# A weight's rounding split between ScalarE and GpSimd, and the work between first attention and first feed-forward stage spread over the attention's last turns

## The chip, the cores and the metric

One NeuronCore of a Trainium2 chip runs the whole program. The metric is the device time of one execution in microseconds, the median of several runs; lower is better.

## What is computed

x has shape (8, 512, 512) and goes through four residual layers, each on a normalised x: `x = x + xattn0(ln(x))`, `x = x + ffn0(ln(x))`, `x = x + xattn1(ln(x))`, `x = x + ffn1(ln(x))`. The attentions read 77 context rows of 384 in 16 heads. The change touches the end of xattn0 and the start of ffn0, which is

```python
def _bitlinear(x, w_latent):
    scale = clip(mean(abs(w_latent), axis=1, keepdims=True), 1e-05, None)
    tern = clip(round(w_latent / scale), -1.0, 1.0)
    return x @ (tern * scale).T          # value of the straight-through form
h = _bitlinear(x, w_fc) + gate * (x @ v.T @ fast_b.T @ u.T)   # w_fc (2048, 512)
r = maximum(h, 0.0)
return _bitlinear(r * r, w_proj)                              # w_proj (512, 2048)
```

So before ffn0 can run, its weights must be loaded, the mean size of each row taken, each element divided, rounded to -1, 0 or 1, and the result turned (transposed), since TensorE needs the contracted dimension on the partitions. The small factors u, fast_b and v are multiplied and scaled beside that, and a bound on h gives a common scale.

## The kernel before, in words

Each engine has one program in a fixed order; semaphores tie them together, and a `meet` (every engine drains and waits for all others) separates the stages. x stays on chip.

xattn0 runs as ten turns `it` of -1 to 8, each of eight units `n`. A unit has scores `S` of the current sequence (line 844), the transposes of the exponentials `T` of the unit before (855), the products with values `PV` of the unit before that (868), and transposes `o` of the output three units back (878); every second unit also a projection `wo` with its add to x (887 on TensorE, 1067 on VectorE). What else a turn holds are the products of the next sequence, so the last sequence's turn (`it` = 7) has none and the turn behind it (`it` = 8) only drains: T, PV and o of units six and seven and three projections. For each unit VectorE adds the mask and takes maxima (998, 1003), GpSimd subtracts them (1119), ScalarE takes the exponential (950), VectorE sums (1008); a transposed tile is split into a high half by ScalarE (955, and 939 for o) and a low half by VectorE (1015, 1058), and VectorE divides (1032). All engines walk these lists in the same order.

w_fc is loaded by `sync_early` (line 1211) as soon as the attention's last weight product is done, since it lies over the attention's weights. After a meet follows `prepare_ffn0`: small loads and w_proj (1219, 1220); sums of absolute values by ScalarE (1225, 1232) and VectorE (1311); u's small products on TensorE (1258, 1263); maxima over partitions by GpSimd (1251, 1253); scales; VectorE's w_fc passes (1339 multiplies and rounds by adding a large constant, 1343 and 1344 make it ternary); u split into three bf16 parts (1356 to 1365); w_proj rounded by ScalarE (1237) and made ternary by VectorE (1370, 1371); transposes (1278, 1287) evicted by ScalarE (1241, 1246); scales spread over partitions (1293, 1383). After another meet `ffn0` begins with the first sequence's statistics (614), GpSimd's reciprocal root (634, 636), normalising (668), transposes (1416), their two halves (1462, 1488), and the first product (1426).

## Time and profile before

| | us |
|---|---|
| median of 3 runs | 2205.01 (2204.03 to 2206.09) |
| the profiled execution | 2204.9 |
| its span, first to last instruction | 2203.1 |
| busy in the span: TensorE, VectorE, ScalarE, GpSimd | 1940.0, 1589.2, 1066.3, 566.2 |
| last add of the first attention ends | 644.55 |
| preparation of ffn0 ends | 715.73 |
| first product of ffn0 starts | 729.07 |

Times are us from the span's start. A busy share is a mean over stages of different kinds, so a stage is read by its own stretch; idle time of an engine costs something only if another engine then waits for it. A duration of TensorE depends on its granted clock, given as a share of full speed (PEclk). In the rows PE is TensorE, PEld its weight loads, DVE VectorE, ACT ScalarE, POOL GpSimd.

### The profile page before, as it was taken

How to read it: one execution, taken by the hardware profiler on the slowest of the kernel's cores; microseconds unless marked ns; L12 is line 12 of the kernel's file. 1: busy time of each engine (PE TensorE's matmuls, PEld its weight loads, DVE VectorE, ACT ScalarE, POOL GpSimd, SP SyncE). 2: the span in 40 equal slices, each digit the busy share in tenths (PEclk: the TensorE clock that was granted, in tenths of full speed). 3: DMA queues.
4: the chain of work that ended last, by engine and by line, in shares of the span. 5: the costliest groups of instructions: out<-in, count | busy, mean ns of one | idle time of the engine just before them, and what ended most of it. 6: DMA issues, size and time to landing. Idle time of an engine off the chain costs nothing.

```text
span 2203.1 us, 34587 instructions
## 1 busy us (share of the span) xinstructions
PE 1940.0 (88%) x13758; PEld 1113.1 (51%) x13758; DVE 1589.2 (72%) x2493; ACT 1066.3 (48%) x1477; POOL 566.2 (26%) x532
## 2 busy tenths in 40 slices
PE   6799999999984799999999939999996278989897
PEld 4566666666653344444444416676664134444443
DVE  6777877777748644455443368889887589999997
ACT  3644444444325432234322235555554488778872
POOL 1522222222200011000110002222221016666665
PEclk9899999999985899999999969999998599999998
DMA  5210000000220100000000030000001000000011
GB/s 195 77 39 1 1 1 1 1 2 1 77 80 0 48 0 0 0 0 0 0 0 0 1 135 2 1 1 1 2 1 39 0 1 1 20 20 20 20 39 39
DMA packets 22679, 47.99 MB, mean 22 GB/s; under 512 B 4480, under 2 KB 4608, under 8 KB 21504
## 3 DMA queue, kind: packets, MB, share of 16 engines
q1 hardware_dynamic: 22544, 46.10, 5.8%
q8 instruction: 96, 1.57, 0.3%
q14 instruction: 39, 0.32, 0.1%
HBM read 37.71 MB, written 8.39 MB: 21 GB/s over the span
## 4 chain that ended last, share of the span: by engine, by line
PE 67%; DVE 23%; ACT 4%; issue 4%; POOL 1%; DMA 1%; POOLq 0%; ACTq 0%; SPq 0%; DVEq 0%
PE psum L887 11%; PE psum L1448 10%; PE psum L803 10%; PE psum L1434 10%; PE psum L855 4%; PE psum L844 4%; PE psum L868 3%; DVE work_mem L2010 3%; DVE w_mem L2018 3%; PE psum L826 2%; DVE work_mem L2001 2%; PE psum L1888 2%; PE psum L878 2%; PE psum L814 1%; PE psum L1876 1%
## 5 line engine op out<-in xcount | busy, mean ns | idle before, releaser
L1119 POOL TENSOR_TENSOR work_mem<-work_mem 128x616 f32<-128x616 f32 x128 | 155.6, 1215 | 569.7 <-DVE work_mem L1003 569.7
L1876 PE MATMUL psum<-w_mem 128*128 128x512 f16 x1024 | 248.1, 389 | 40.8 <-DVE work_mem L2010 39.2
L803 PE MATMUL psum<-work_mem,w_mem 128*128 128x512 f16 x1152 | 262.7, 381 | 3.7 <-DVE work_mem L1040 1.6
L887 PE MATMUL psum<-w_mem,work_mem 128*128 128x512 f16 x1152 | 261.7, 382 | 2.8 <-DVE work_mem L1058 2.8
L1448 PE MATMUL psum<-w_mem,work_mem 128*128 128x512 f16 x1024 | 231.9, 389 | 17.1 <-DVE work_mem L1509 17.1
L1434 PE MATMUL psum<-work_mem,w_mem 128*128 128x512 f16 x1024 | 241.9, 379 | 0.0
L955 ACT ACTIVATE work_mem<-psum 77x1024 f16<-77x1024 f32 x128 | 130.3, 1018 | 128.3 <-PE psum L855 127.8
L2125 POOL TENSOR_TENSOR work_mem<-work_mem,ctxT 128x512 f32<-128x512 f32 x120 | 182.3, 1549 | 27.9 <-DVE ctxT L2051 15.0
L1876 PEld LDWEIGHTS psum<-w_mem 128*128 128x128 f16 x1024 | 98.4, 99 | 169.9 <-DVE work_mem L2010 54.6
L887 PEld LDWEIGHTS psum<-w_mem,work_mem 128*128 128x128 f16 x1152 | 111.9, 98 | 127.9 <-DVE work_mem L1058 3.3
L803 PEld LDWEIGHTS psum<-work_mem,w_mem 128*128 128x128 f16 x1152 | 110.8, 98 | 126.1 <-issue 4.2
L1448 PEld LDWEIGHTS psum<-w_mem,work_mem 128*128 128x128 f16 x1024 | 101.6, 100 | 143.0 <-DVE work_mem L1509 15.8
L950 ACT ACTIVATE work_mem<-work_mem,consts 128x616 f32<-128x616 f32 x128 | 103.0, 805 | 139.1 <-POOL work_mem L1119 138.4
L1015 DVE TENSOR_TENSOR work_mem<-psum,work_mem 77x1024 f16<-77x1024 f32 x128 | 153.5, 1199 | 22.5 <-ACT work_mem L955 22.0
L1517 DVE TENSOR_TENSOR work_mem<-psum,w_mem 128x512 f32<-128x512 f32 x32 | 22.1, 692 | 197.8 <-PE psum L1448 197.8
L1434 PEld LDWEIGHTS psum<-work_mem,w_mem 128*128 128x128 f16 x1024 | 100.2, 98 | 120.3
L1534 POOL TENSOR_TENSOR x_sb<-x_sb,work_mem 128x512 f32 (+1 forms) x32 | 40.5, 1265 | 442.7 <-DVE work_mem L1517 442.7
L855 PE MATMUL psum<-id,work_mem 128*77 128x128 f32 x1024 | 135.7, 276 | 12.0 <-DVE work_mem L1015 7.8
L1473 ACT ACTIVATE work_mem<-psum,consts 128x512 f32<-128x512 f32 x128 | 88.0, 687 | 100.7 <-PE psum L1438 100.7
L1888 PE MATMUL psum<-w_mem,work_mem 128*128 128x512 f16 x512 | 133.1, 389 | 2.9 <-DVE work_mem L2064 2.9
L855 PEld LDWEIGHTS psum<-id,work_mem 128*77 128x77 f32 x1024 | 119.3, 149 | 28.5 <-DVE work_mem L1015 15.5
L926 ACT ACTIVATE work_mem<-psum,consts 128x512 f16<-128x512 f32 x96 | 65.5, 684 | 139.7 <-PE psum L803 139.5
(285 smaller groups left out, 3551.5 us busy)
## 6 DMA issues: line engine op xcount, KB each, us to landing
x_sb<-in_x SPq DMA_DIRECT2D x8, 1024.0 KB, 7.7
out_x<-x_sb SPq DMA_DIRECT2D x8, 1024.0 KB, 4.3
w_mem<-in_w_fc SPq DMA_DIRECT2D x1, 4096.0 KB, 14.8
work_mem<-in_w_proj SPq DMA_DIRECT2D x1, 4096.0 KB, 13.9
work_mem<-in_w2T SPq DMA_DIRECT2D x4, 1024.0 KB, 10.5
x_sb<-in_L_wkv SPq DMA_DIRECT2D x2, 1536.0 KB, 14.1
w_mem<-in_w1T SPq DMA_DIRECT2D x3, 1024.0 KB, 7.1
x_sb<-in_L_wq SPq DMA_DIRECT2D x1, 2048.0 KB, 7.7
```

The lines of the kernel that those rows point to most:

```text
L803: last = pe.matmul(psum[:, bank(p), :], wq[:, wi, k, j * P:(j + 1) * P], xT[:, xi, k, :], start=(n == 0), stop=(n == 3 * KC - 1))
L855: last = pe.transpose(psum[0:NKEY, 2 + h // 4, (h % 4) * P:(h % 4 + 1) * P], e[:, g0 % 2, h, :], id32[:])
L887: last = pe.matmul(psum[:, bank(p), :], oT[:, t % 2, oi, c, :], wo[:, wi, c, :], start=(n == 0), stop=(n == 3 * OC - 1))
L950: act.activation(e[:, g0 % 2], e[:, g0 % 2], ACT.Exp, scale=w["sc_exp"]).then_inc(sexp, 1)
L955: act.activation(eT[0:NKEY, g0 % 2, 0].rearrange("p h n -> p (h n)"), psum[0:NKEY, 2:4, :].rearrange("p a n -> p (a n)"), ACT.Copy).then_i ...
L1015: dve.tensor_tensor(eT[0:NKEY, g0 % 2, 1].rearrange("p h n -> p (h n)"), psum[0:NKEY, 2:4, :].rearrange("p a n -> p (a n)"), eT[0:NKEY, g0 ...
L1119: pool.tensor_tensor(e[:, g0 % 2], e[:, g0 % 2], mx[:, g0 % 2].unsqueeze(2).to_broadcast([P, 8, NKEY]), ALU.subtract).then_inc(less, 1)
L1434: pe.matmul(bank, w["fcT"][:, n % KC, m * P:(m + 1) * P], xT[:, n // KC, n % KC, :], start=(n == 0), stop=False)
L1448: last = pe.matmul(psum[:, 6 + t % 2, :], h[:, i, m, t * P:(t + 1) * P], w["projT"][:, m, :], start=(m == 0 and i == 0), stop=(m == MH - 1 ...
L1876: last = pe.matmul(psum[:, g % FB, :], w["w1"][:, n % KC, m * P:(m + 1) * P], xT[:, b % 2, n // KC, n % KC, :], start=(n == 0), stop=(n == ...
L1888: last = pe.matmul(to, z16[:, (b * MH + m) % ZR, t * P:(t + 1) * P, 0], w["w2"][:, m, :], start=False, stop=(m == MH - 1))
L2125: pool.tensor_tensor(z[:, (b * MH + r) % ZR, :], y[:, (b * MH + r) % YR, :], s_b, ALU.mult).then_inc(scaled, 1)
```

## The change

`prepare_ffn0` no longer stands between two meets: the meet ahead of it is gone, and its work is handed to the attention as `last_turn`, functions that each engine calls at places of the last two turns. Tables (`ACT_WORK`, `DVE_WORK`) say after which unit what is done: the sums of w_fc after units two to seven of the last turn, its rounding, the ternary passes and w_proj's sums in the draining turn. Of w_fc's sixteen row blocks ScalarE now sums all, rounds the first eight itself (after the first unit of the draining turn), and GpSimd rounds the other eight after its last subtraction, with a `tensor_scalar` that multiplies by the row's factor and adds the constant. VectorE makes each half ternary (`fc ternary 0`, `fc ternary 1`). Maxima over partitions go through TensorE (a transpose, a reduction, a one-column product) instead of GpSimd. u is prepared per row on 256 elements instead of 2048 and turned by TensorE. To let the loads come early, the attention's buffers are laid out by even and odd sequences; w_proj is loaded over the even ones once sequence six is done. What is left, the sixteen groups of eight transposes, their evictions (even groups VectorE, odd groups ScalarE), w_proj's ternary passes and the first sequence's statistics and normalising, follows the attention without a meet; one meet then opens ffn0. Core of the diff:

```diff
+        free_at, last_turn = {}, {}
...
-            kbd = s.cut([2, 2, OC, HPG, NKEY], F16)
-            v = s.cut([2, 2, NH, OW], F16)
-            q = s.cut([2, 2, OC, SEQ], F16)
-            xT = s.cut([2, KC, SEQ], F16)
+            odd = s.at
+            q1, kbd1, v1 = s.cut([2, OC, SEQ], F16), s.cut([2, OC, HPG, NKEY], F16), s.cut([2, NH, OW], F16)
+            even = s.at
+            q0, xT = s.cut([2, OC, SEQ], F16), s.cut([2, KC, SEQ], F16)
+            kbd0, v0 = s.cut([2, OC, HPG, NKEY], F16), s.cut([2, NH, OW], F16)
+            q, kbd, v = (q0, q1), (kbd0, kbd1), (v0, v1)
...
+                    elif L == 0 and b == NSEQ - 1:
+                        last_turn["tensor"](pe, u)
...
+                        elif L == 0 and it >= NSEQ - 1:
+                            last_turn["scalar"](act, it - NSEQ + 1, n)
...
+                        if L == 0 and it >= NSEQ - 1:
+                            last_turn["vector"](dve, it - NSEQ + 1, n)
...
+                if L == 0:
+                    last_turn["gpsimd"](pool)
+                    last_turn["rstd"](pool)
...
+            ACT_WORK = {(0, 2): [('fc sums', (0, 1, 2))], (0, 3): [('fc sums', (3, 4, 5))], (0, 4): [('fc sums', (6, 7)), ('gate', ())], (0, 5): [('fc sums', (8, 9, 10))], (0, 6): [('fc sums', (11, 12, 13))], (0, 7): [('fc sums', (14, 15))], (1, 0): [('fc rounded', (0, 1, 2, 3, 4, 5, 6, 7))], (1, 1): [('proj sums', (0,))], (1, 2): [('proj sums', (1, 2))], (1, 3): [('proj sums', (3,))], (1, 4): [('proj rounded', (0, 1))], (1, 5): [('proj rounded', (2, 3))]}
+            DVE_WORK = {(0, 6): ['fc scales 0'], (0, 7): ['fc scales 1'], (1, 1): ['fc ternary 0'], (1, 2): ['bound'], (1, 3): ['fc ternary 1'], (1, 4): ['proj scales', 'u', 'v'], (1, 5): ['statistics']}
+            BOUNDARY_WORK = {2: ['bound', 'normalise'], 3: ['proj 0'], 5: ['proj 1'], 7: ['proj 2'], 9: ['proj 3']}
+            U_AT, BOUND_AT, U_STORE_AT = 3, 1, 4
...
+            ACT_GROUPS = (1, 3, 5, 7, 9, 11, 13, 15)
...
             def sync_early(sp):
-
                 sp.wait_ge(att_sems["f_full"], att_last[0])
-                sp.dma_start(raw_fc, d["w_fc"].rearrange("(m p) n -> p m n", p=P)).then_inc(got_fc, 16)
-
-            ahead["ffn0"] = sync_early
-
-            def sync(sp):
                 for dst, src in ((uT[0:RANK], d["uT"]), (fb[0:RANK], d["fb"]),
                                  (vT, d["vT"].rearrange("(k p) n -> p k n", p=P)),
-                                 (gate, d["gate"].to_broadcast([P, 1])), (sel, d["sel"])):
+                                 (gate, d["gate"].to_broadcast([P, 1]))):
                     sp.dma_start(dst, src).then_inc(got, 16)
+                for i in range(2):
+                    m = slice(i * HALF, (i + 1) * HALF)
+                    sp.dma_start(raw_fc[:, m, :], d["w_fc"].rearrange("(m p) n -> p m n", p=P)[:, m, :])\
+                        .then_inc(got_fc[i], 16)
+                sp.wait_ge(att_sems["pv_full"], (NSEQ - 1) * 2 * NT)
                 sp.dma_start(raw_pj, d["w_proj"].rearrange("(m p) n -> p m n", p=P)).then_inc(got_pj, 16)
 
+            ahead["ffn0"] = sync_early
+
...
+            def in_last_scores(pe, u):
+                def turn(column, done):
+                    pe.transpose(psum[0:1, 0, free:free + P], column, id32[:]).then_inc(done, 1)
+
+                def to_all(value, done):
+                    pe.matmul(psum[:, 0, free:free + 1], ones[0:1, :], value[0:1, :], start=True, stop=True)\
+                        .then_inc(done, 1)
+
+                if u == 1:
+                    pe.wait_ge(top, 1)
+                    turn(rowmax_v, top_turned)
+                elif u == 2:
+                    pe.wait_ge(top_max, 1)
+                    to_all(top_v, top_spread)
+                elif u == 3:
+                    pe.wait_ge(got, 16 * 4)
+                    for m in range(MH):
+                        c = free + m % HALF * RANK
+                        last = pe.matmul(psum[:, m // HALF, c:c + RANK], uT[0:RANK, m * P:(m + 1) * P], fb[0:RANK],
+                                         start=True, stop=True)
+                    last.then_inc(small_mm, 1)
+
+            def scalar_in_last_turn(act, it, n):
+                def sums_of_fc(rows):
+                    for h in range(1 + rows[-1] // HALF):
+                        act.wait_ge(got_fc[h], 16)
+                    for m in rows:
+                        act.activation(junk[:, 0:DM], raw_fc[:, m, :], ACT.Abs, accum_out=sums[:, m:m + 1])\
+                            .then_inc(summed, 1)
+                        act.wait_ge(summed, m + 1)
+
+                def round_fc(rows):
+                    act.wait_ge(fc_scaled, 1 + rows[-1] // HALF)
+                    for m in rows:
+                        act.activation(raw_fc[:, m, :], raw_fc[:, m, :], ACT.Identity, bias=roundc,
+                                       scale=rscale[:, m:m + 1]).then_inc(fc_rounded, 1)
+
...
+            def vector_in_last_scores(dve, u):
+                if u == 1:
+                    dve.wait_ge(top_turned, 1)
+                    dve.tensor_reduce(top_v[0:1], psum[0:1, 0, free:free + P], AX_X, ALU.max).then_inc(top_max, 1)
+                elif u == 2:
+                    dve.wait_ge(top_spread, 1)
+                    step(dve, dve.tensor_copy(av, psum[:, 0, free:free + 1]))
+                elif u == 3:
+                    dve.wait_ge(small_mm, 1)
+                    for h in range(2):
+                        m = slice(h * HALF, (h + 1) * HALF)
+                        u_fb = psum[:, h, free:free + P].rearrange("p (m r) -> p m r", r=RANK)
+                        dve.tensor_reduce(bsum[:, m], u_fb, AX_X, ALU.add, apply_absolute_value=True)
+                        step(dve, dve.tensor_copy(u_keep[:, m, :], u_fb))
+
+            def vector_work(dve, what):
...
+                def ternary(raw, nat, done):
+                    step(dve, dve.tensor_scalar(nat, raw, ROUND, 1.0, ALU.subtract, ALU.min))
+                    dve.tensor_scalar(nat, nat, -1.0, None, ALU.max).then_inc(done, 1)
+
+                def ternary_fc(h):
+                    dve.wait_ge((fc_rounded, fc_rounded_pool)[h], HALF)
+                    m = slice(h * HALF, (h + 1) * HALF)
+                    ternary(raw_fc[:, m, :].rearrange("p m n -> p (m n)"),
+                            nat_fc[:, m, :].rearrange("p m n -> p (m n)"), fc_ready)
+
+                def parts_of_u():
+                    dve.wait_ge(fc_scaled, 2)
+                    step(dve, dve.tensor_scalar(gr, rscale[:, 0:MH], gav, None, ALU.mult))
+                    dve.wait_ge(fc_ready, 2)
+                    step(dve, dve.tensor_tensor(un, u_keep, gr.unsqueeze(2).to_broadcast([P, MH, RANK]), ALU.mult))
...
+            def gpsimd_after_last_turn(pool):
+                pool.wait_ge(fc_scaled, 2)
+                for m in range(HALF, MH):
+                    pool.tensor_scalar(raw_fc[:, m, :], raw_fc[:, m, :], rscale[:, m:m + 1], ROUND, ALU.mult, ALU.add)\
+                        .then_inc(fc_rounded_pool, 1)
+
...
+            def tensor(pe):
+                for done, n in (("s_free", units), ("t_free", units), ("pv_free", units), ("f_free", items)):
+                    pe.wait_ge(att_sems[done], n)
+                for g, (kind, i) in enumerate(GROUPS):
+                    if g == U_AT:
+                        pe.wait_ge(parts_ready, 1)
+                        for m in range(MH):
+                            last = pe.transpose(psum[:, m // 4, m % 4 * P:(m % 4 + 1) * P],
+                                                parts_u[:, m].rearrange("p x y r -> p (x y r)"), id32[:])
+                        last.then_inc(u_turned, 1)
+                    if g == BOUND_AT:
+                        pe.wait_ge(top, 2)
+                        pe.transpose(psum[0:1, 4, 0:P], bmax, id32[:]).then_inc(top_turned, 1)
+                    if g == BOUND_AT + 1:
+                        pe.wait_ge(top_max, 2)
+                        pe.matmul(psum[:, 4, 0:1], ones[0:1, :], top_b[0:1, :], start=True, stop=True)                            .then_inc(top_spread, 1)
+                    pe.wait_ge(*((fc_ready, 1 + i // (HALF // 2)) if kind == "fc" else (pj_ready, i // 2 + 1)))
+                    if g >= 3:
+                        pe.wait_ge(stored[g - 3 in ACT_GROUPS],
+                                   1 + sum((x in ACT_GROUPS) == (g - 3 in ACT_GROUPS) for x in range(g - 3)))
+                    to = bank16(5 + g % 3)
+                    for j in range(8):
+                        if kind == "fc":
+                            m, k = 2 * i + j // KC, j % KC
+                            piece = nat_fc[:, m, k * P:(k + 1) * P]
+                        else:
+                            m, c = 8 * (i % 2) + j, i // 2
+                            piece = nat_pj[c][:, m * P:(m + 1) * P]
+                        last = pe.transpose(to[:, j, :], piece, id16[:])
+                    last.then_inc(turned, 1)
+                pe.wait_ge(diag_done, KC)
...
-            def gpsimd(pool):
-                pool.wait_ge(v_top, 1)
-                pool.partition_all_reduce(av, rav, P, RMAX).then_inc(v_all, 1)
-                pool.wait_ge(b_top, 1)
-                pool.partition_all_reduce(btop, bmax, P, RMAX).then_inc(b_all, 1)
...
-                for m in range(MH):
-                    ins = dve.tensor_scalar(raw_fc[:, m, :], raw_fc[:, m, :], rscale[:, m:m + 1], ROUND, ALU.mult,
-                                            ALU.add)
-                step(ins)
-                fl = nat_fc.rearrange("p m n -> p (m n)")
-                step(dve.tensor_scalar(fl, raw_fc.rearrange("p m n -> p (m n)"), ROUND, 1.0, ALU.subtract, ALU.min))
-                dve.tensor_scalar(fl, fl, -1.0, None, ALU.max).then_inc(fc_ready, 1)
...
+                def ternary_proj(m):
+                    dve.wait_ge(pj_rounded, m + 1)
+                    step(dve, dve.tensor_scalar(nat_pj[m], raw_pj[:, m, :], ROUND, 1.0, ALU.subtract, ALU.min))
+                    dve.tensor_scalar(nat_pj[m], nat_pj[m], -1.0, None, ALU.max).then_inc(pj_ready, 1)
...
+                for g in range(len(GROUPS)):
+                    for what in BOUNDARY_WORK.get(g, ()):
+                        if what == "bound":
+                            scales_of_bound()
+                        elif what in ("proj 0", "proj 1", "proj 2", "proj 3"):
+                            ternary_proj(int(what[-1]))
+                        else:
+                            vector_work(dve, what)
+                    if g not in ACT_GROUPS:
+                        dve.wait_ge(turned, g + 1)
+                        dve.tensor_copy(place(g), turned_group(g)).then_inc(stored_dve, 1)
+                dve.wait_ge(spread, 1)
+                dve.tensor_copy(out_scale, psum[:, 4, :])
+
...
-                norm.statistics(dve, 0)
-                for t in range(NT):
-                    norm.normalise(dve, 0, t)
                 store_x_lo(0, 0)
...
+            last_turn["statistics"] = lambda dve: norm.statistics(dve, 0)
+            last_turn["rstd"] = lambda pool: norm.rstds(pool, 0)
+            last_turn["normalise"] = first_x
...
         beside_att0 = len(parts["sync"])
-        meet()
         w1 = prepare_ffn0()
```

On ScalarE at the end of the attention (L939, now L948, splits o; L1225 and L1285 are sums of w_fc, L1232 and L1298 of w_proj, L1292 and L1305 the roundings), before:

```order
L939 ACTIVATE work_mem<-psum 128x512
L955 ACTIVATE work_mem<-psum 77x1024
L939 ACTIVATE work_mem<-psum 128x512 x3
L1225 ACTIVATE w_mem,work_mem<-w_mem 128x512 x10
L1229 ACTIVATE work_mem<-work_mem 128x1
L1232 ACTIVATE w_mem,work_mem<-work_mem 128x2048 x4
L1237 ACTIVATE work_mem<-work_mem,consts 128x2048 x4
```

and now:

```order
L1285 ACTIVATE work_mem<-w_mem 128x512 x2
L964 ACTIVATE work_mem<-psum 77x1024
L948 ACTIVATE work_mem<-psum 128x512
L1292 ACTIVATE w_mem<-w_mem,consts,work_mem 128x512 x8
L948 ACTIVATE work_mem<-psum 128x512
L1298 ACTIVATE work_mem<-work_mem 128x2048
L948 ACTIVATE work_mem<-psum 128x512
L1298 ACTIVATE work_mem<-work_mem 128x2048 x3
L1305 ACTIVATE work_mem<-work_mem,consts 128x2048 x4
```

Eight roundings and a sum of w_proj now stand between the three last splits of o, which stood in one row.

On VectorE at the same place (L1032/L1045 divides, L1058/L1071 low half of o, L1067/L1080 add to x, L1351 and L1352 the ternary passes of half of w_fc), before:

```order
L1032 TENSOR_TENSOR work_mem<-psum,work_mem 128x512
L1058 TENSOR_TENSOR work_mem<-psum,work_mem 128x512
L1067 SCALAR_TENSOR_TENSOR x_sb<-psum,work_mem,x_sb 128x512
L1058 TENSOR_TENSOR work_mem<-psum,work_mem 128x512
L1067 SCALAR_TENSOR_TENSOR x_sb<-psum,work_mem,x_sb 128x512
L1304 MEMSET consts 128x1
```

and now:

```order
L1045 TENSOR_TENSOR work_mem<-psum,work_mem 128x512
L1071 TENSOR_TENSOR work_mem<-psum,work_mem 128x512
L1351 TENSOR_SCALAR work_mem<-w_mem 128x4096
L1352 TENSOR_SCALAR work_mem<-work_mem 128x4096
L1080 SCALAR_TENSOR_TENSOR x_sb<-psum,work_mem,x_sb 128x512
L1071 TENSOR_TENSOR work_mem<-psum,work_mem 128x512
L1380 TENSOR_TENSOR work_mem<-work_mem 128x1
L1381 SCALAR_TENSOR_TENSOR work_mem<-work_mem 128x16
L1383 TENSOR_REDUCE work_mem<-work_mem 128x1
L1351 TENSOR_SCALAR work_mem<-w_mem 128x4096
L1352 TENSOR_SCALAR work_mem<-work_mem 128x4096
L1080 SCALAR_TENSOR_TENSOR x_sb<-psum,work_mem,x_sb 128x512
```

The two halves of w_fc's ternary passes moved ahead of the last two adds to x, the second behind GpSimd's roundings.

On GpSimd after its last subtraction (L1119, now L1134) and bias adds (L1124, now L1139), before:

```order
L1124 TENSOR_TENSOR x_sb<-x_sb,work_mem 128x512
L1119 TENSOR_TENSOR work_mem<-work_mem 128x616 x4
L1251 ISA
L1251 ISA work_mem<-work_mem 128x1
L1253 ISA work_mem<-work_mem 128x1
L634 ISA
```

and now:

```order
L1139 TENSOR_TENSOR x_sb<-x_sb,work_mem 128x512
L1134 TENSOR_TENSOR work_mem<-work_mem 128x616 x4
L1419 TENSOR_SCALAR w_mem<-w_mem,work_mem 128x512 x8
L634 TENSOR_TENSOR work_mem<-work_mem,epsilon 128x4
L636 TENSOR_TENSOR work_mem<-work_mem,neghalf 128x4
```

The two maxima over partitions left this engine, and eight roundings took their place.

## Rows read from the trace of the kernel before

**Rows 1.** By stretch: length, busy PE, PEld, DVE, ACT, POOL (count), PEclk, DMA share.

```profile
571.80:605.00 33.20, 32.42 (x352) 23.52 (x351) 27.30 (x40) 12.37 (x17) 11.00 (x9) 1.00 0.36 128
605.00:620.00 15.00, 13.11 (x134) 9.35 (x131) 11.56 (x18) 5.02 (x7) 2.43 (x2) 0.89 0.01 2
620.00:644.55 24.55, 20.13 (x144) 10.73 (x142) 10.98 (x17) 4.38 (x7) 1.22 (x1) 1.00 0.00 1
644.55:715.73 71.18, 36.71 (x208) 27.59 (x208) 50.47 (x81) 39.70 (x57) 0.73 (x2) 0.57 0.17 62
715.73:729.07 13.34, 3.91 (x16) 3.15 (x17) 7.34 (x18) 2.17 (x4) 1.26 (x2) 0.62 0.54 197
```

**Rows 2.** Timeline, the boundary's ends: start, duration, engine, line, operation, [idle before <- releaser].

```profile
643.80 0.75 DVE L1067 SCALAR_TENSOR_TENSOR x_sb<-psum,work_mem,x_sb 128x512 f32<-128x512 f32 x1 [5.45 <-PE psum L887]
...
715.04 0.69 DVE L1383 COPY w_mem<-psum 128x512 f32<-128x512 f32 x1 [7.02 <-PE psum L1293]
...
715.88 2.47 DVE L614 BATCH_NORM_STATS2 work_mem<-x_sb 128x6 f32<-128x512 f32 x4
...
720.99 1.94 PE L1416 MATMUL psum<-id,work_mem 128*128 128x128 f32 x8 [5.99 <-DVE work_mem L668]
...
729.07 2.31 PE L1426 MATMUL psum<-work_mem,w_mem 128*128 128x512 f16 x5 [2.09 <-DVE work_mem L1488]
```

**Rows 3.** The chain of waits within the preparation: start, us, what.

```profile
649.13 6.97 PE psum L1258 x32
...
683.27 2.19 DVE work_mem L1356
...
699.25 4.44 DVE work_mem L1370
703.72 2.31 DVE work_mem L1371
```

**Rows 4.** Timeline, second unit of the last sequence's turn.

```profile
579.81 0.96 PE L844 MATMUL psum<-work_mem 128*128 128x154 f16 x12
...
580.64 0.69 DVE L1058 TENSOR_TENSOR work_mem<-psum,work_mem 128x512 f16<-128x512 f32 x1 [0.41 <-ACT work_mem L939]
```

**Rows 5.** Groups by line and shape, ScalarE, whole span: busy us, mean ns | idle before.

```profile
L664 ACT ACTIVATE work_mem<-x_sb,work_mem 128x512 f32<-128x512 f32 x64 | 50.0, 805 | 16.0 <-POOL work_mem L658 15.8
...
L1237 ACT ACTIVATE work_mem<-work_mem,consts 128x2048 f32<-128x2048 f32 x4 | 8.1, 2083 | 13.6 <-DVE work_mem L1347 13.6
L1246 ACT ACTIVATE w_mem<-psum 128x1024 f16<-128x1024 f16 x8 | 7.6, 1025 | 6.2 <-PE psum L1287 6.2
...
L1225 ACT ACTIVATE w_mem<-w_mem 128x512 bf16<-128x512 f32 x10 | 6.3, 629 | 7.3 <-DVEq L2157 7.0
```

**Rows 6.** The page's DMA issues: queue, count, size of each, us to landing.

```profile
w_mem<-in_w_fc SPq DMA_DIRECT2D x1, 4096.0 KB, 14.8
```

**Rows 7.** Timeline, the last sequence's seventh unit and the draining turn.

```profile
611.28 6.28 PE L887 MATMUL psum<-w_mem,work_mem 128*128 128x512 f16 x24
...
620.10 1.22 POOL L1119 TENSOR_TENSOR work_mem<-work_mem 128x616 f32<-128x616 f32 x1 [7.72 <-DVE work_mem L1003]
...
629.75 0.60 ACT L939 ACTIVATE work_mem<-psum 128x512 f16<-128x512 f32 x1 [5.33 <-PE psum L878]
...
638.41 5.35 PE L887 MATMUL psum<-w_mem,work_mem 128*128 128x512 f16 x24 [1.41 <-DVE work_mem L1058]
```

**Rows 8.** Groups by line and shape: an add on GpSimd, a rounding on VectorE.

```profile
L1124 POOL TENSOR_TENSOR x_sb<-x_sb,work_mem 128x512 f32<-128x512 f32 x32 | 40.6, 1267 | 0.0
...
L1339 DVE TENSOR_SCALAR w_mem<-w_mem,work_mem 128x512 f32<-128x512 f32 x16 | 6.4, 476 | 0.0
```

**Rows 9.** Timeline of VectorE and GpSimd in the attention's second turn.

```profile
91.52 1.21 POOL L1119 TENSOR_TENSOR work_mem<-work_mem 128x616 f32<-128x616 f32 x1 [3.17 <-DVE work_mem L1003]
...
91.61 1.14 DVE L409 TENSOR_TENSOR consts<-consts 128x1 f32<-128x1 f32 x1
...
94.22 0.16 DVE L1161 TENSOR_TENSOR work_mem<-work_mem 128x4 f32<-128x4 f32 x1
```

367 lines of the change are left out of this document (183 added, 184 removed).

## The prediction

> **What bounds the kernel now.** I read the stretches around the boundary first [rows 1]. In the last two stretches of the first attention TensorE is the engine that does not rest: 32.42 of 33.20 us busy, then 20.13 of 24.55. Between 644.55 and 715.73, 71.18 us, nobody is full: TensorE 36.71, VectorE 50.47, ScalarE 39.70, GpSimd 0.73. The reader is to see there a stage in which the engines wait for each other in turn. Its ends come from the timeline [rows 2]: the attention's last add to x ends at 643.80 + 0.75 = 644.55, the preparation's last copy at 715.04 + 0.69 = 715.73, then the first feed-forward normalises its first sequence and its first product (line 1426) starts at 729.07. The chain of waits in the stage [rows 3] is one thread through all engines: 16 small float32 products on TensorE (6.97), which start only after a load, then VectorE's u arithmetic (ten pieces from 683.27 to 699.25), then its 4.44 and 2.31 us passes over w_proj, then transposes. So the stage is a latency chain of 71.18 + 13.34 = 84.5 us, while ScalarE (12.37 of 33.20 busy) and GpSimd were half empty before it [rows 1].
>
> **What the change does to the attention.** Everything is worked out for the profiled execution, 2204.9 us (span 2203.1), beside a median of 2205.01; 0.1 us apart, so no correction. The last sequence's turn and the empty turn behind it now carry extra work. On TensorE three pieces stand ahead of scores. At the second unit it waits for VectorE's row maximum, which is queued behind the lower half at line 1058: 580.64 + 0.69 = 581.33 [rows 4], plus a memset and a 64-element reduction (0.3 together, an estimate from the 0.69 of 512 elements) and a 1-row transpose (0.2), so scores that began at 579.81 begin at about 581.9: +2.1. At the third unit a one-column product, +0.2. At the fourth the 16 products u x fast_b: the same 32 passes took 6.97 us [rows 3] in a stage whose mean granted clock was 0.57 [rows 1]; at the 1.00 of this stretch that is 6.97 x 0.57 = 4.0, with 6.97 as the other end. Together **+6.3**, since TensorE has no gap here to absorb it. Queued behind each of these waits are this unit's scores, and behind them VectorE's subtraction, GpSimd and the exponential.
> VectorE's own additions there (about 1.7 for v's arithmetic, 1.6 to read the 16 products, 1.0 for scales) lie in its 33.20 - 27.30 = 5.9 us of idle time [rows 1], beside TensorE's projections. ScalarE's 16 sums of w_fc cost 0.629 each [rows 5] and 0.2 for reading the accumulator (an estimate), 13.3 in all, spread over six units; ScalarE idles 33.20 - 12.37 = 20.8 in the first of these stretches alone [rows 1]: nothing. If that cover were gone, 13.3. w_fc takes 14.8 us to land [rows 6], w_proj is of the same size; the one is issued after the last query product as before, now behind four small loads, the other some 10 us later, and their first readers come 20 and 50 us after that: nothing.
>
> In the empty turn ScalarE rounds eight rows of w_fc between two splits of the output. Before, it split o at 629.75 [rows 7]; now 629.75 + 6.3 + 0.6 = 636.65, then eight roundings at 0.805 [rows 5] end at 643.1, the next split at 643.7, VectorE's lower half at 644.4. Then VectorE makes half of w_fc ternary, (4.44 + 2.31) / 2 = 3.4 [rows 3], 647.8, an add 0.75, the last lower half 0.69: 649.2. Only then can the last projection start on TensorE, which began at 638.41 [rows 7]: **+10.8** in all, the attention's last add ends at about 655.4.
>
> **GpSimd's share.** Its last subtraction was at 620.10 + 1.22 [rows 7], now 627.6; VectorE's scales, which it waits for, come after ScalarE's last two sums, about 631. VectorE asks for its eight rows after the last lower half and the bound's three small steps, at about 649.8, so the eight may last 18.8 us, 2.35 each, and as VectorE would wait for the last projection until 654.6 anyway, 2.5 each cost nothing. No row shows a one-input instruction with two scalar operations on GpSimd. Adding two 128x512 tensors takes it 1.267 [rows 8]; VectorE does this very step in 6.4 / 16 = 0.40 a row [rows 8]. Between 0.40 and, if each of the two operations were such a pass, 2.53 a row, I take 1.27, nearest in engine and size: 10.1 in all, hidden at either end but for a trifle. On VectorE's thread the eight rows would be 3.2 us of path.
> [...]
> There is a row against free use of both: a VectorE instruction on 128x4 elements of two SBUF inputs took 0.16, but one of a single element 1.14 while GpSimd subtracted, and ended with it, at 92.75 and 92.73 [rows 9]. Between 631 and 641 VectorE reads PSUM or one tensor; its first ternary pass comes after. So one such wait at most, 0 to 1.5, taken as 0.
> The Trainium skill (SBUF — State Buffer, section "Who interferes with whom") calls this an exclusive lock, held for a whole instruction, that a two-port VectorE pass meets too; by it the ternary passes would wait if the roundings ran past 645, and the sum would be 1.5 us higher.
>
> **The boundary.** From the last add VectorE has one queue: w_proj's scales 0.35; u's parts, some eleven steps of 256 elements at about 0.4 (half of line 1383's 0.69 for 512 [rows 2] plus the start), less overlap, 4.0; v 0.5; statistics 2.47 [rows 2] and 0.5. Then eight evictions of 1024 elements: ScalarE takes 1.02 for one [rows 5]; VectorE did 512 float32 in 0.69, so between 0.69 (two halves at once) and 1.2; I take 1.2, nearest to one element at a time: 9.6. Bound and its scales with two small round trips through TensorE, 2.9; normalising four tiles, 1.9; w_proj in four pieces, 4.44 + 2.31 = 6.75 [rows 3]; the last transposes and the spread, 1.5; the copy 0.7. The sum is **31.2**: 655.4 to 686.6. ScalarE's four w_proj roundings, 8.1 [rows 5], start with the scales and end near 664, before the first piece is asked for at about 671. TensorE's groups (8 transposes) are shorter than VectorE's pair of eviction and piece.
> After the meeting the first transposes start at once: statistics and normalising are done, so of 13.34 us remain 729.07 - 720.99 = 8.1 [rows 2], plus 0.1. First product at 694.8 instead of 729.07: **34.3 us earlier**. What follows is untouched. 2204.9 - 34.3 = 2170.6, I say 2170.5.
>
> **Rivals.**
> Clock. After TensorE's pauses of the 605 to 620 stretch (13.11 busy of 15.00) the mean granted clock was 0.89 [rows 1], and the projection at 611.28 took 6.28 where the last one took 5.35 [rows 7]. The last projection now starts after a longer pause, as may two others: +0.9 each, or, at the lower level (1.2 GHz) throughout, +5 each. Against it: the next stretch, 20.13 busy of 24.55, kept 1.00 [rows 1]. Three wholly slow ones would give 2185.
> GpSimd slow, and slower than before. The eight roundings stand ahead of the last add and of everything else in VectorE's queue; from 2.5 us each, each further us costs 8. At 6.8 the gain is gone, at 7.4 the kernel is 0.2% slower: 2210 for 7.4. For it: 1.27 already is three times VectorE's price, and no row has this instruction. Against: its subtraction of 128x616 took 1.22 [rows 7]. At 4 us it would be 2170.5 + 12 = 2182.5.
> The extra work does not hide. If ScalarE's sums lay on the thread of exponentials, 13.3 more: 2184. Against: its idle time.
> Better than thought: evictions at 0.69 (-4.1) and 45 neighbouring VectorE instructions that overlap by some 0.08 (-3.6): 2163.
>
> **How the numbers follow.** The mechanism with its sizes 0.78; slow clock or unhidden sums beyond the range 0.07; GpSimd between 4.2 and 6.8 us 0.05; GpSimd beyond 0.03; the gain cancelled within 0.2% 0.02; better than the low end 0.05. Range: low 2161 (the better case with the small products at 3.5 instead of 4.0 and shorter u steps), high 2184 (sum + 3 for the products at 6.97, + 5 for one slow projection, + 4 for GpSimd at 3 instead of 2.5, + 1.5 for the lock). About 0.2% (4.4 us) is what a measurement of this kernel tells from no change. Faster 0.95, same 0.02, slower 0.03.
>
> **What would show it.** Right: the last add to x near 655; GpSimd's eight rows ended before VectorE's second w_fc pass; from the last add to the last copy near 31 us with VectorE nearly full; first feed-forward product near 695. Wrong: VectorE waiting for GpSimd ahead of its second w_fc pass; TensorE's clock low from 610 on; scores waiting for exponentials behind ScalarE's sums; or later stages that differ from before.

## The result and the profile after

The changed kernel takes **2172.42 us** (median; 2167.98 to 2176.50) beside 2205.55 (2204.03 to 2207.24) of the kernel before: a ratio of 0.9849, 95% interval 0.9821 to 0.9877, 33.1 us less. The forecast was 2170.5, worked out as 34.3 less than the profiled 2204.9. The profiled execution is one of the shorter ones, 2167.98 with a span of 2165.8.

Stretches of the kernel after, columns as in [rows 1]: the draining turn to the last add to x, the boundary, and from its last copy to the first feed-forward product.

```profile
620.00:660.11 40.11, 32.00 (x212) 17.19 (x209) 24.44 (x37) 24.17 (x37) 7.79 (x10) 0.87 0.00 1
660.11:686.44 26.33, 14.24 (x155) 13.04 (x155) 23.61 (x57) 17.57 (x13) 1.22 (x2) 0.81 0.00 1
686.44:692.95 6.51, 2.19 (x16) 1.73 (x17) 2.58 (x4) 2.17 (x4) 0.00 (x0) 0.86 0.78 266
```

The 71.18 us of preparation in [rows 1] are now 26.33, and VectorE is busy for 23.61 of them: what was a thread through all engines is one engine's queue. The 13.34 us behind it are 6.51.

The timeline of the kernel after in the last sequence's turn, TensorE: start, duration, engine, line, [idle before <- releaser].

```profile
583.54 0.27 PE L1260 MATMUL psum<-id,work_mem 128*1 128x128 f32 x1 [1.65 <-DVE work_mem L1404]
...
595.03 3.74 PE L1276 MATMUL psum<-work_mem,w_mem 16*128 16x16 f32 x32
598.70 1.56 PE L853 MATMUL psum<-work_mem 128*128 128x154 f16 x12
600.06 1.91 PE L864 MATMUL psum<-id,work_mem 128*77 128x128 f32 x8
```

The first row is v's maximum, which waits 1.65 us for VectorE; the second is the sixteen small products, 3.74 us. Behind them scores take 1.56 and transposes 1.91 us, where the same lines take 0.96 and 1.04 behind the products of the other units: over these 3.27 us (598.70 to 601.97) the granted clock was 0.53.

The same view of the draining turn, for GpSimd, ScalarE, VectorE and TensorE in that order:

```profile
632.15 5.36 POOL L1419 TENSOR_SCALAR w_mem<-w_mem,work_mem 128x512 f32<-128x512 f32 x8 [3.24 <-DVE work_mem L1348]
...
639.38 5.74 ACT L1292 ACTIVATE w_mem<-w_mem,consts,work_mem 128x512 f32<-128x512 f32 x8
645.02 0.58 ACT L948 ACTIVATE work_mem<-psum 128x512 f16<-128x512 f32 x1
...
645.63 0.69 DVE L1071 TENSOR_TENSOR work_mem<-psum,work_mem 128x512 f16<-128x512 f32 x1 [4.82 <-ACT work_mem L948]
646.24 2.28 DVE L1351 TENSOR_SCALAR work_mem<-w_mem 128x4096 f16<-128x4096 f32 x1
...
651.50 2.28 DVE L1351 TENSOR_SCALAR work_mem<-w_mem 128x4096 f16<-128x4096 f32 x1
653.81 1.23 DVE L1352 TENSOR_SCALAR work_mem<-work_mem 128x4096 f16<-128x4096 f16 x1
659.36 0.75 DVE L1080 SCALAR_TENSOR_TENSOR x_sb<-psum,work_mem,x_sb 128x512 f32<-128x512 f32 x1 [4.32 <-PE psum L896]
...
651.10 8.22 PE L896 MATMUL psum<-w_mem,work_mem 128*128 128x512 f16 x24 [4.97 <-DVE work_mem L1071]
```

GpSimd's eight rows take 5.36 us, 0.67 each, and end at 637.51. VectorE asks for them at 651.50, 14 us later. What VectorE does wait for is ScalarE: 4.82 us ahead of 645.63, for a split that stands behind ScalarE's own eight roundings (5.74 us from 639.38). After its two ternary passes VectorE waits again, 4.32 us ahead of 659.36, for the last projection, which takes 8.22 us at a granted clock of 0.64 (651.10 to 659.32) instead of the 5.35 of [rows 7].

The boundary's end in the same view, answering to [rows 2]: the last copy, the first transposes, the first product.

```profile
685.75 0.69 DVE L1516 COPY w_mem<-psum 128x512 f32<-128x512 f32 x1 [0.70 <-PE psum L1466]
...
686.53 1.10 PE L1549 MATMUL psum<-id,work_mem 128*128 128x128 f32 x8 [0.82 <-DVEq L2294]
...
692.95 5.19 PE L1559 MATMUL psum<-work_mem,w_mem 128*128 128x512 f16 x12 [2.09 <-DVE work_mem L1621]
```

The last add to x ends at 660.11, the boundary at 685.75 + 0.69 = 686.44, and the first product starts at 692.95.

Groups of the kernel after by line and shape, VectorE, in the boundary: busy us, mean ns | idle before.

```profile
L1514 DVE COPY w_mem<-psum 128x1024 f16<-128x1024 f16 x8 | 5.4, 681 | 0.6 <-PE psum L1462 0.6
```

VectorE evicts a group of 1024 in 0.681 us, not in the 1.2 that the prediction took.

### The profile page after: what moved, and what is told of

Same layout as the page of the kernel before. It is cut to its first block, busy times and chain, and to the rows that moved or that the text cites. A ratio compares the mean times of both kernels' runs of the same rounds, so it can differ in the third digit from the quotient of the medians.

```text
span 2165.8 us, 34552 instructions
## 1 busy us (share of the span) xinstructions
PE 1927.0 (89%) x13740; PEld 1103.8 (51%) x13740; DVE 1566.5 (72%) x2483; ACT 1067.8 (49%) x1482; POOL 570.9 (26%) x538
## 4 chain that ended last, share of the span: by engine, by line
PE 68%; DVE 21%; ACT 4%; issue 3%; POOL 1%; DMA 1%; ACTq 0%; POOLq 0%; SPq 0%; DVEq 0%
PE psum L896 11%; PE psum L1581 11%; PE psum L810 10%; PE psum L1567 10%; PE psum L864 4%; PE psum L853 4%; PE psum L877 3%; DVE work_mem L2147 2%; DVE w_mem L2155 2%; PE psum L833 2%; PE psum L2013 2%; DVE work_mem L2138 2%; PE psum L2025 2%; PE psum L887 2%; PE psum L821 1%
## 5 line engine op out<-in xcount | busy, mean ns | idle before, releaser
L1134 POOL TENSOR_TENSOR work_mem<-work_mem 128x616 f32<-128x616 f32 x128 | 155.6, 1215 | 575.2 <-DVE work_mem L1016 575.2
L2013 PE MATMUL psum<-w_mem 128*128 128x512 f16 x1024 | 253.9, 396 | 37.1 <-DVE work_mem L2147 35.5
```

The costliest lines, as they stand in the source:

```text
L1134: pool.tensor_tensor(e[:, g0 % 2], e[:, g0 % 2], mx[:, g0 % 2].unsqueeze(2).to_broadcast([P, 8, NKEY]), ALU.subtract).then_inc(less, 1)
L2013: last = pe.matmul(psum[:, g % FB, :], w["w1"][:, n % KC, m * P:(m + 1) * P], xT[:, b % 2, n // KC, n % KC, :], start=(n == 0), stop=(n == ...
```

## The experiments

All the loads and the attention up to its last turn are the same instructions in every kernel here, yet the last sequence's first scores began between 570.79 and 574.00 (571.79 in the kernel before, 573.71 in the one after). So the table counts in three stretches from there: A, from these scores to the end of the last add to x; B, from there to the first feed-forward product; C, from there to the end of the span. Each of A, B and C is read from one profiled execution, the median and the ratio to the kernel before from the runs. Each ratio is taken against runs of the kernel before that were made beside it, whose medians lie between 2205.06 and 2205.59. In the cuts of code, `...` stands for lines left out, and of the long tables only the changed entries are shown.

| kernel | median us | ratio, 95% interval | A | B | C |
|---|---|---|---|---|---|
| before | 2205.55 | | 72.76 | 84.52 | 1474.03 |
| after | 2172.42 | 0.9849, 0.9821 to 0.9877 | 86.40 | 32.84 | 1472.85 |
| after, again | 2172.75 | 0.9856, 0.9841 to 0.9871 | 86.59 | 34.15 | 1478.97 |
| 1 eight rows on VectorE | 2172.68 | 0.9850, 0.9836 to 0.9863 | 87.01 | 34.27 | 1478.84 |
| 2 eight rows on ScalarE | 2171.69 | 0.9845, 0.9831 to 0.9858 | 86.85 | 34.83 | 1475.91 |
| 3 sixteen rows on GpSimd | 2165.54 | 0.9825, 0.9811 to 0.9838 | 80.16 | 32.85 | 1472.77 |
| 4 GpSimd three times over | 2174.42 | 0.9850, 0.9832 to 0.9868 | 87.30 | 34.49 | 1479.91 |
| 5 GpSimd six times over | 2181.96 | 0.9899, 0.9884 to 0.9914 | 99.46 | 32.85 | 1472.65 |
| 6 the same, pass in rows | 2179.96 | 0.9885, 0.9867 to 0.9903 | 99.21 | 32.85 | 1472.84 |
| 7 statistics behind the meeting | 2170.36 | 0.9843, 0.9829 to 0.9856 | 86.89 | 35.39 | 1473.02 |
| 8 small products late | 2169.70 | 0.9840, 0.9827 to 0.9854 | 83.13 | 34.30 | 1479.13 |
| 9 both 3 and 8 | 2166.00 | 0.9814, 0.9801 to 0.9828 | 80.21 | 34.23 | 1478.56 |
| 10 and VectorE's queue | 2160.56 | 0.9787, 0.9770 to 0.9804 | 82.66 | 26.02 | 1478.12 |
| 11 and products in the waits | 2152.26 | 0.9759, 0.9744 to 0.9775 | 73.67 | 28.82 | 1474.54 |

### The changed kernel once more

> The changed kernel once more, unaltered. Its four runs were 2167.98, 2168.36, 2176.48 and 2176.50: two levels 8 us apart. Theory A: the upper level is a stretch where TensorE was granted its lower clock for longer (mean granted clock 0.951 there, 0.955 to 0.957 in the lower level), after the boundary, since nothing but TensorE changes with it. Then times at both levels again, and if the profiled execution is of the upper one, one stretch shows a lower granted clock and 8 us more, the others the same time. Theory B: a difference in the loads or the start; then the granted clock by stretch is the same and one wait is longer.

The two levels came back in the profiles: C is 1478.97 here and 1472.85 in the first profile of the same kernel. Theory A holds for the part that was followed. In each feed-forward sequence but the last TensorE waits 2.02 us ahead of the first output product; the first such product in the two profiles of the same kernel, and the stretches around it (the last three figures of a stretch: granted clock, DMA share, GB/s):

```profile
732.11 7.08 PE L1581 MATMUL psum<-w_mem,work_mem 128*128 128x512 f16 x32 [2.02 <-DVE work_mem L1642]
```

```profile
729.05:739.03 9.98, 7.96 (x42) 3.99 (x41) 3.55 (x6) 2.81 (x5) 0.00 (x0) 1.00 0.01 2
```

and once more

```profile
730.94 8.77 PE L1581 MATMUL psum<-w_mem,work_mem 128*128 128x512 f16 x32 [2.02 <-DVE work_mem L1642]
```

```profile
727.88:739.55 11.67, 9.65 (x42) 4.42 (x41) 3.55 (x6) 2.80 (x5) 0.00 (x0) 0.85 0.01 1
```

The product takes 7.08 us at a granted clock of 1.00 over the stretch and 8.77 at 0.85. Of the seven such products three took 7.08 us and four 8.77 in the first profile, one and six in the second. That is 2 x 1.69 = 3.4 of the 6.1 us between the two C; most of the rest lies behind the feed-forward stage and was not followed. The kernel before has three of 7.08 and a C of 1474.03. So a time of this kernel carries some 6 us that the change does not decide, and smaller differences between kernels are read from A and B. These are not free of it either: A differs by 0.2 and B by 1.3 us between the two profiles of this kernel, and nearly all of the 1.3 lies in the last three groups of transposes of the boundary, which took 1.50 us at a granted clock of 1.00 in the first profile and 2.72 at 0.50 in the second.

### Experiment 1: the eight rows on VectorE

```diff
-                dve.wait_ge((fc_rounded, fc_rounded_pool)[h], HALF)
...
+                round_second_half(dve) if h else dve.wait_ge(fc_rounded, HALF)
```

`round_second_half` is the eight `tensor_scalar` instructions of GpSimd, on VectorE.

> GpSimd's eight roundings given to VectorE, at the head of its second ternary pass. Theory A (the prediction's: on VectorE's thread the eight rows are 3.2 us of path): the last add to x ends 1.8 to 3.2 us later than the 660.11 of the changed kernel, and the time rises by as much. Theory B (VectorE there waits 4.32 us for the last projection anyway, which takes 8.22 us at a lower clock): the passes end near 658.3 instead of 655.04, still ahead of the projection, and nothing moves: within 0.3 us of the changed kernel's level.

The result is theory B's. TensorE's last projection and VectorE in the timeline:

```profile
651.79 6.99 PE L896 MATMUL psum<-w_mem,work_mem 128*128 128x512 f16 x24 [4.97 <-DVE work_mem L1071]
...
652.19 3.25 DVE L1419 TENSOR_SCALAR w_mem<-w_mem,work_mem 128x512 f32<-128x512 f32 x8
655.47 2.29 DVE L1351 TENSOR_SCALAR work_mem<-w_mem 128x4096 f16<-128x4096 f32 x1
657.80 1.23 DVE L1352 TENSOR_SCALAR work_mem<-work_mem 128x4096 f16<-128x4096 f16 x1
658.94 0.75 DVE L1080 SCALAR_TENSOR_TENSOR x_sb<-psum,work_mem,x_sb 128x512 f32<-128x512 f32 x1
```

The eight rows take 3.25 us of VectorE, the passes end at 659.03, and the projection, 6.99 us here, at 658.78: VectorE has eaten its whole wait and the add starts within 0.3 us of where it would have. A is 87.01 beside 86.59, the median is the same. This hangs on the slow projection: had it taken 5.35 us, it would have ended at 657.14 and the passes 1.9 us behind it (an estimate from these rows).

### Experiment 2: the eight rows on ScalarE

```diff
-(1, 2): [('proj sums', (1, 2))]
+(1, 2): [('fc rounded', (8, 9, 10, 11, 12, 13, 14, 15)), ('proj sums', (1, 2))]
```

> GpSimd's eight rows given to ScalarE, behind its last split of the output. Theory A (no engine's share matters there, because VectorE's second pass has 4.3 us to spare before the last projection ends): ScalarE rounds them until 653.9, VectorE's second pass ends at 657.4, the sums of w_proj end at 660.1 where they are asked for at 660.0: within 0.5 us of the changed kernel. Theory B (ScalarE becomes the bound): w_proj's sums and with them its scales and roundings come 2 to 6 us later and the boundary grows by as much.

The result is theory A's. ScalarE in the timeline, its second eight roundings and the end of its last sum of w_proj:

```profile
648.14 5.73 ACT L1292 ACTIVATE w_mem<-w_mem,consts,work_mem 128x512 f32<-128x512 f32 x8
...
659.65 0.19 ACT L1298 ACTIVATION_READ_ACCUMULATOR work_mem<-work_mem 128x1 f32 x1
```

VectorE asks for w_proj's scales 0.91 us before they can be made, and that is all: A 86.85, B 34.83 beside 34.15, the median within 1 us of the changed kernel's. So at this place in the program, with the last projection as late as it is, GpSimd's half could lie on any of the three engines.

### Experiment 3: all sixteen rows on GpSimd

```diff
-(1, 0): [('fc rounded', (0, 1, 2, 3, 4, 5, 6, 7))],
...
-                pool.wait_ge(fc_scaled, 2)
-                for m in range(HALF, MH):
+                for m in range(MH):
+                    pool.wait_ge(fc_scaled, 1 + m // HALF)
```

> All sixteen rows rounded by GpSimd (0.67 us each in the changed kernel's trace, 10.7 in all), none by ScalarE. Theory A (ScalarE's eight roundings, 5.74 us between two splits of the output, are what holds the last projection): the split that began at 645.02 begins near 640.6, VectorE's first ternary pass runs in its own wait, the last projection starts near 647.5 instead of 651.10: 3.6 us less, and up to 6.5 less if the shorter pause also leaves TensorE its clock (5.35 instead of 8.22 us for the projection). Theory B (VectorE's passes hold it): no more than 1 us less. If GpSimd at work slows VectorE's passes, 1 to 3 us more.

The result is theory A's, near its upper end. ScalarE's split, VectorE's first pass, the last projection and the last add:

```profile
639.38 0.60 ACT L948 ACTIVATE work_mem<-psum 128x512 f16<-128x512 f32 x1 [1.06 <-PE psum L887]
...
640.62 2.28 DVE L1351 TENSOR_SCALAR work_mem<-w_mem 128x4096 f16<-128x4096 f32 x1
...
646.43 5.35 PE L896 MATMUL psum<-w_mem,work_mem 128*128 128x512 f16 x24 [1.48 <-DVE work_mem L1071]
...
651.83 0.75 DVE L1080 SCALAR_TENSOR_TENSOR x_sb<-psum,work_mem,x_sb 128x512 f32<-128x512 f32 x1 [1.44 <-PE psum L896]
```

The turn began 1.3 us earlier than in the first profile. The split that stood at 645.02 begins at 639.38, VectorE's first pass moves from 646.24 to 640.62 into a wait, TensorE pauses 1.48 us instead of 4.97 ahead of its last projection, and that takes 5.35. A falls from 86.40 to 80.16, 3.4 us by the projection's start and 2.9 by its length (granted clock 1.00 instead of 0.64), and the median by 6.9. The cost of the change's split lay in the half it gave to ScalarE.

### Experiments 4 to 6: what a slower GpSimd costs

Each of GpSimd's roundings is done twice more (4) or five times more (5) into spare memory.

```diff
                 for m in range(HALF, MH):
+                    for _ in range(5):
...
+                        pool.tensor_scalar(spare[:, n % 4 * DM:(n % 4 + 1) * DM], raw_fc[:, m, :], rscale[:, m:m + 1],
+                                           ROUND, ALU.mult, ALU.add).then_inc(again, 1)
                     pool.tensor_scalar(raw_fc[:, m, :], raw_fc[:, m, :], rscale[:, m:m + 1], ROUND, ALU.mult, ALU.add)\
```

> GpSimd's roundings three times over, 2.0 us a row, ending near 648.3: under the 2.5 us a row that the prediction held to cost nothing. Theory A (the prediction's): nothing moves, within 0.3 us of the changed kernel at the last add to x. Theory B (VectorE's first ternary pass, which asks at about 646.2, gets no turn until GpSimd has ended): the pass takes 4.3 us instead of 2.28, the last projection starts 2 us later, and the last add ends up to 2 us later.

> Every rounding of GpSimd is done six times, five of them into spare memory: some 4.0 us a row, 32 us in all. Theory A (the prediction's: on the path only once they end after VectorE has nothing else to do): they end near 664, VectorE's second ternary pass then takes 3.5 and the add 0.75, so the last add to x ends near 668.5 instead of 660.1: 8.4 us later than in the changed kernel, 2178 to 2182. Theory B (GpSimd at work also keeps VectorE's first ternary pass or its other passes waiting): 2 to 6 us more than that, and the pass 2.28 or 1.23 us longer in the trace.

Three times over, VectorE's first ternary pass and GpSimd's last rounding:

```profile
646.53 4.09 DVE L1351 TENSOR_SCALAR work_mem<-w_mem 128x4096 f16<-128x4096 f32 x1
...
647.79 0.69 POOL L1427 TENSOR_SCALAR w_mem<-w_mem,work_mem 128x512 f32<-128x512 f32 x1
```

The pass takes 4.09 us instead of 2.28 and so gets its turn only as GpSimd ends, at 648.48. Up to GpSimd's last subtraction this profile and the first of the changed kernel are alike (53.99 and 53.98 us after the turn's first scores); the last projection then starts at 79.20 instead of 77.39. That is theory B, with 1.8 us. In A 0.9 of it is left, since the projection took 7.31 instead of 8.22.

Six times over, in the order of time: VectorE's pass, GpSimd's roundings, ScalarE's last read of a sum, VectorE's second pass, GpSimd:

```profile
646.88 10.80 DVE L1351 TENSOR_SCALAR work_mem<-w_mem 128x4096 f16<-128x4096 f32 x1
...
652.65 5.50 POOL L1425 TENSOR_SCALAR work_mem<-w_mem,work_mem 128x512 f32<-128x512 f32 x5
...
654.53 0.19 ACT L1298 ACTIVATION_READ_ACCUMULATOR work_mem<-work_mem 128x1 f32 x1
657.71 1.58 DVE L1352 TENSOR_SCALAR work_mem<-work_mem 128x4096 f16<-128x4096 f16 x1
658.13 1.72 POOL L1427 TENSOR_SCALAR w_mem<-w_mem,work_mem 128x512 f32<-128x512 f32 x1
```

The pass over 128x4096 elements takes **10.80 us instead of 2.28** while GpSimd runs without a gap; some thirteen of GpSimd's instructions go by. When it has its turn it holds GpSimd up, whose five instructions take 5.50 instead of 3.36 and the one behind them 1.72 instead of 0.69. A is 13.1 us longer than in the first profile of the changed kernel and 12.9 longer than in the second, where theory A had 8.4: GpSimd ends at 667.86 instead of 664.3, and VectorE's second pass and the add (4.2) come behind that. VectorE waits for GpSimd there:

```profile
667.89 2.29 DVE L1351 TENSOR_SCALAR work_mem<-w_mem 128x4096 f16<-128x4096 f32 x1 [6.47 <-POOL w_mem L1427]
```

This is theory B, and the pass lost far more than the 2.28 us expected of it. But the 8.5 us that it lost are not the price, since the last add stands behind GpSimd's end. Of the 4.7 us over theory A, 1.6 lie ahead of GpSimd's first rounding (60.00 us after the turn's scores instead of 58.44), and the rest is what VectorE's passes cost GpSimd: 2.14 + 1.03 = 3.2.

Experiment 6 cuts that pass into eight instructions of one row.

> GpSimd six times as slow again (its roundings run without a gap until about 664), and VectorE's first ternary pass over half of w_fc cut into eight instructions of one row, about 0.30 us each. Theory A (a VectorE instruction of this kind waits until GpSimd ends an instruction, and gets its turn then): each of the eight takes up to 0.67 us more, 8 us in all at most and nearer 3, none over 1.0 us. Theory B (VectorE gets no turn as long as GpSimd has its next instruction ready, but by chance): single instructions wait several of GpSimd's, 2 us and more, as the whole pass did, 10.80 us instead of 2.28.

The eight instructions' shortest, median and longest duration in ns, first and last start:

```profile
L1353 DVE TENSOR_SCALAR work_mem<-w_mem x8: 407/832/8923, 646.5 to 658.6; 128x512 f16<-128x512 f32 x8
```

Neither theory holds whole: the first row took 8.92 us, the other seven some 4.1 together, taking turns with GpSimd. So the long wait is one wait, not a price of each instruction. In both runs the turn came some 0.67 us after ScalarE's last instruction in that stretch had ended (654.72 and 655.40 in experiment 5, 654.30 and 654.97 here, counting a pass at 2.28 and a row at 0.41 back from its end). Whether that is the cause was not tried; it stays open.

### Experiment 7: the statistics behind the meeting

```diff
-(1, 5): ['statistics']}
...
-2: ['bound', 'normalise'],
+2: ['bound'],
```

In addition `norm.statistics`, the reciprocal root and the normalising go back to the start of ffn0.

> The first feed-forward sequence's statistics, reciprocal root and normalising put back behind the meeting. Theory A (VectorE is full in the boundary, so what is taken off its queue there, 2.46 + 0.5 + 1.92 = 4.9 us, comes back behind the meeting as 5.1 to 6): within 1 us of the changed kernel. Theory B (VectorE would have waited for ScalarE's roundings of w_proj or for TensorE in that time, so that the statistics were free): the last copy of the boundary ends where it did, 26.3 us after the last add, and the time rises by 4 to 6 us.

The result is theory A's. The boundary ends 22.13 us after the last add (659.89 to 682.02), 4.2 sooner, and the first product comes 13.26 us behind it instead of 6.51. In B, 35.39, it loses 1.2 to 2.6 us, 1.7 of them in the first two groups of transposes, which take 1.94 and 1.97 us at a granted clock of 0.50, the first behind a pause of 5.92, instead of 1.10 and 1.09 at 1.00. The median is 2.1 us lower, which is less than C varies by.

### Experiment 8: the small products in the draining turn

```diff
-                elif u == 3:
+                elif u == -1:
                     pe.wait_ge(got, 16 * 4)
+                    pe.wait_ge(att_sems["s_free"], units)
```

The products are called behind the next but last projection, and VectorE reads them ahead of the bound.

> The sixteen small products of u with fast_b, which stand ahead of the fourth unit's scores, moved into the draining turn, where TensorE waited 4.97 us for VectorE; VectorE's reading of them (1.6 us) moves there too. Theory A (TensorE is what bounds the last turn up to there, so the 3.74 us of the products and the 1 us of lower clock seen behind them go from the path, and in the draining turn they lie in a pause): last unit's subtraction on GpSimd 4 to 5 us earlier, the last add to x 4 to 5 us earlier, up to 7 if the shorter pause keeps TensorE's clock for the last projection; time 2165 to 2168.5. Theory B (the last turn is bound by the round through VectorE, GpSimd and ScalarE in its second half, so that the units catch up): last subtraction less than 2 us earlier.

The result is theory A's in kind and smaller in size. TensorE, products and last projection:

```profile
641.30 3.74 PE L1279 MATMUL psum<-work_mem,w_mem 16*128 16x16 f32 x32
646.34 6.94 PE L896 MATMUL psum<-w_mem,work_mem 128*128 128x512 f16 x24 [1.30 <-DVE work_mem L1073]
```

GpSimd's last subtraction comes 51.85 us after the turn's first scores, 53.98 in the first profile of the changed kernel and 55.60 in the second: 2.1 to 3.8 less, where 4 to 5 was expected. Part of the difference is a wait of 0.87 us for VectorE ahead of the fifth unit's scores, which the changed kernel does not have. Here too the third unit's scores came late for no reason of the program (14.81 us after the first, 13.19 in the first profile, 14.83 in the second, where the granted clock from the second unit's scores to the third's was 0.65). The last projection starts at 75.40 instead of 77.39 or 79.14. The pause is 1.30 us, and the projection nevertheless took 6.94: a short pause is not enough to say that the clock stays. A is 3.3 us less, the median 2.7.

### Experiments 9 to 11: put together

> Sixteen rows on GpSimd and the small products in the draining turn, both. If the two gains add: 4 to 5 us under the kernel with sixteen rows on GpSimd alone, 2160 to 2162. If TensorE's pause in the draining turn is now too short for the products (1.48 us with sixteen rows on GpSimd, the products 3.7), the last projection starts 2 to 3 us later than by the sum and no more than 2 us remain of it.

The two gains do not add: A is 80.21 where sixteen rows on GpSimd alone gave 80.16. With VectorE out of the way TensorE's pause is gone, and the 3.74 us of products stand in the place of the 1.48 us pause: they left the last turn and lengthened the draining one.

Experiment 10 also takes work off VectorE's queue in the boundary:

```diff
-(0, 7): ['fc scales 1']
+(0, 7): ['fc scales 1', 'statistics']
...
-(1, 3): ['fc ternary 1'], (1, 4): ['proj scales', 'u', 'v'], (1, 5): ['statistics']}
+(1, 3): ['fc ternary 1', 'proj scales', 'u', 'v']}
...
-            ACT_GROUPS = (1, 3, 5, 7, 9, 11, 13, 15)
+            ACT_GROUPS = (1, 2, 3, 4, 5, 6, 7, 9, 11, 13, 15)
```

> Both again, and in the boundary: v's maximum turned one unit later (its wait for VectorE, 1.65 us, goes), statistics in the last turn ahead of the draining one, w_proj's scales, u and v ahead of the last add to x, and eleven of sixteen evictions on ScalarE instead of eight. If VectorE's queue is the boundary, 3 us of statistics, 4.4 of u and v and 2 of evictions leave it, and some 3 come back ahead of the last add: last add to last copy near 18 us instead of 26.3, time near 2152. If ScalarE's roundings of w_proj or its evictions take its place, 21 to 23 us and near 2157.

The boundary is 18.64 us, as the first theory had it; B is 26.02. But the time stayed 8 us above that theory's 2152, since the last add came later:

```profile
645.95 7.28 PE L896 MATMUL psum<-w_mem,work_mem 128*128 128x512 f16 x24
...
651.41 0.20 DVE L1365 TENSOR_SCALAR work_mem<-work_mem 128x16 f32<-128x16 f32 x1
...
655.52 0.74 DVE L1082 SCALAR_TENSOR_TENSOR x_sb<-psum,work_mem,x_sb 128x512 f32<-128x512 f32 x1
```

The projection ends near 653.2, and VectorE adds at 655.52, because u's steps stand ahead. The projection itself took 7.28 us with no pause ahead of it. The stretch of the last projection in experiment 9 and in this one, in the columns of [rows 1]:

```profile
646.57:651.92 5.35, 5.35 (x25) 2.26 (x24) 4.97 (x9) 3.02 (x4) 0.00 (x0) 1.00 0.00 0
```

```profile
645.95:653.23 7.28, 7.28 (x25) 2.76 (x24) 6.72 (x17) 3.35 (x3) 0.00 (x0) 0.73 0.00 1
```

In both the small products run right up to it, and they took 3.74 us there and 5.08 here: the clock fell without a pause. The median, 2160.56 (ratio 0.9787), is below both kernels.

> The best kernel so far, with three moves more: half of the small products ahead of the draining turn's first transposes, where TensorE waited 2.03 us for the exponential, half ahead of the last projection; v's copies into the draining turn's first unit; u's parts again behind the last add to x, which they had held back (it ended at 656.26 although the projection was done near 653). If that holds: last projection near 643 instead of 645.95, last add near 649.5, boundary 18.6 + 4 = 22.5, first feed-forward product near 678.5 instead of 682.28: 3 to 4 us less. If VectorE's queue as a whole is the bound, what is only moved on it gives nothing: within 1 us.

In experiment 11 v's copies are written over a quarter of u before the products have read it, so these values are wrong; instructions and waits are as told, and v's copies would have to come later in a kernel to be used. It was faster than forecast:

```profile
640.00 5.35 PE L896 MATMUL psum<-w_mem,work_mem 128*128 128x512 f16 x24
```

Half of the products take 1.95 us, TensorE has no pause ahead of its last projection, which starts 67.53 us after the turn's scores (72.35 in experiment 10) and takes 5.35. A is 73.67, 0.9 over the kernel before, with the work that the change put there still in it.

## Why the prediction was right, step by step

In the main the mechanism was the predicted one, but the sum was as close as it was by errors that cancel, which is luck: +1.9 and +2.9 us ahead of the last add against -4.9 and -1.7 behind it. The steps are compared in the first profile, in which the first product came 36.12 us earlier (forecast 34.3).

- **The start, 0 forecast, +1.9 us.** The turn began at 573.71 instead of 571.79 after the same instructions; no step of the change, and not foreseen.
- **The last turn, +6.3 forecast, +6.1.** Relative to its first scores, the second unit's came 1.92 us later (2.1 forecast), the third's 0.40 more (0.2), the fourth's 3.77 more (4.0 from the clock's ratio; the products took 3.74): +6.09. Mechanism and sum were right. The ratio used the stretch's mean clock of 0.57; over the 6.97 us themselves it was 0.50, which would have given 3.5. ScalarE's sums of w_fc lay beside, as said: TensorE's two waits for the exponential, 1.89 and 2.03, were 1.89 and 1.90 before.
- **To the end of the draining turn, +10.8 forecast, last turn included, +10.8.** The last projection started 77.39 us after the turn's scores instead of 66.62: +10.77. The chain is the predicted one: o's split behind eight roundings (0.72 each, not 0.805), VectorE's split, half of w_fc's ternary, an add, a split; it ended when forecast because the roundings were 0.7 us shorter and began 0.8 later. In four other profiles of the same order it was 79.1; the 1.7 us between lie in moments of the last turn with a lower granted clock, between the second and third unit or behind the small products.
- **The last projection, 0 in the sum, +2.9.** This is the clock rival, priced at 0.9 to 5, and it came true: 8.22 us in the first profile, 6.66 in the second, 6.99 in experiment 1, each behind a wait of 4.97 and at a granted clock of 0.64, 0.80 and 0.76. The rows of the pause were in the sum; a lower clock behind it should have been too. The pause alone does not decide it: the projection took 5.35 behind 1.48 us in experiment 3 and with no pause in 9 and 11, but 7.28 with no pause in experiment 10.
- **GpSimd, 1.27 a row, hidden.** It was hidden, but at 0.67 a row. The nearest row was chosen by engine and size, an add of two tensors; the instruction has one. The Trainium skill (GPSIMD Engine Reference, section 4.1) sets its factor of two on operations of two inputs and calls one input roughly line-rate. GpSimd's 0.67 for one input beside 1.27 for two goes that way, though VectorE does these rows in 0.41 (experiment 1). The size was off, and nothing hung on it.
- **"The eight rows would be 3.2 us of path on VectorE": wrong.** They take 3.25 there, but hardly any of it is path while the last projection is late (experiment 1); with a projection of 5.35, as the prediction had it, 1.9 would have been. So GpSimd's share, in the title of the change, bought nothing that could be measured here; the half left to ScalarE cost 6.2 in A and 6.9 in the median (experiment 3).
- **"Up to 2.5 us a row costs nothing": wrong.** At 2.0 a row VectorE's pass already waited 1.8 us (experiment 4). The step that failed is "one such wait at most, 0 to 1.5": it supposed a wait for the end of one instruction. At 0.67 a row GpSimd ends before VectorE's pass asks, so this did not touch the time. At 4.0 a row the prediction gave 2182.5 and the run 2181.96. The path was the one told, VectorE waiting 6.47 us for GpSimd ahead of its second pass, but the closeness is luck: A grew by 13.1 us, of which 3.2 are a hold-up of GpSimd by VectorE's passes that the prediction did not have, and the median grew by 9.5.
- **The boundary, 31.2 forecast, 26.33.** The mis-sized term is VectorE's evictions: 8 x (1.2 - 0.68) = 4.2 of the 4.9. Both ends, 0.69 and 1.2, were written down and the wrong one taken, by a row of float32. The Trainium skill (VectorE: DVE Perf Modes, section "Why PSUM operands drop a tier") lets 16-bit data from PSUM pass at up to two elements a cycle; 1024 in 0.681 beside 512 of float32 in 0.69 agrees. u's parts (3.7), statistics (2.8) and the bound (3.0) were within 0.3 of their terms.
- **The meeting, 8.2 forecast, 6.5.** The transposes took 1.10 and 1.09 us at a granted clock of 1.00, and 1.94 and 1.97 in the kernel before. The mean granted clock of the whole stretch is 0.86; in [rows 1] it is 0.62. With the statistics back behind the meeting they took 1.94 and 1.97 again, at 0.50 (experiment 7).
- **"What follows is untouched": true of the work, not of the time.** C was 1.2 us shorter in the first profile and 4.9 longer in the second. The first profile's execution fell by 36.9 us and the median by 33.1, because two of the four runs were some 8 us longer than it. That C is what lengthened them is likely, but they left no profile, so it is not shown.

## What to carry to other kernels

Price an engine's share by the place where its result is waited for: three engines could do these eight rows with the same time for the whole kernel, while the other eight, which stood ahead of a 0.6 us split on ScalarE, cost 6.9 us. Ask of a moved step what is queued behind it on its engine, and put long steps where that engine's next consumer is late. Give GpSimd elementwise work on one input only where it ends before VectorE starts a long pass: there it was free, and beside such a pass it made that pass wait up to 8.5 us at once.

## What the hardware did that was not expected

A VectorE `tensor_scalar` over 128x4096 elements of SBUF took 10.80 us instead of 2.28 beside a GpSimd whose instructions of 0.67 us followed each other without a gap, and one of 128x512 took 8.92 instead of 0.41; after that first wait the two took turns. Its passes on PSUM in the same stretch (0.69) were not touched. The Trainium skill (SBUF — State Buffer, section "Who interferes with whom") tells of a lock held for a whole instruction. A wait for one instruction of 0.67 us would be far shorter than this one, during which some thirteen went by; why it ended when it did is open.

The same output product of 32 matrix multiplies took 7.08 or 8.77 us in two executions of one kernel, behind the same wait of 2.02 us, at a granted clock of 1.00 or 0.85 in the stretch (full speed is the 2.4 GHz level). Whether a pause costs clock is not settled by its length: behind 1.48 us the last projection took 5.35 at 1.00, behind 1.30 it took 6.94 at 0.77, and in experiment 10 it took 7.28 at 0.73 with no pause ahead of it.
